# A seven-deep ring of row gathers on GpSimd: the next chunk's indices are copied ahead of the last gather of the present chunk

## The chip, the cores and the metric

The kernel runs on one core of one Trainium2 chip. The metric is the time of one execution on the device in microseconds (us). Shorter is better.

## The reference, cut to what matters

A graph of 100,000 nodes with 64 features each and 25,000 edges goes through four stages, each of which gathers the rows of the edges' source nodes and sums them per destination node. Cut to what is computed:

```python
def _L0_gnn_ref(x, edge_index, W1, b1, W2, b2, pool_w):   # 6 blocks of 2 layers
    for l in range(2):                                    # a layer, nodes in the edges and all others
        agg = jax.ops.segment_sum(ew * x[src], dst, num_segments=n_nodes)
        h = relu(concatenate([x, agg], -1) @ W1[bi, l] + b1[bi, l])
        x = x + h @ W2[bi, l] + b2[bi, l]
    # between blocks: keep the nodes with the highest scores (top_k), later put them back

x = layernorm(x + _L0_gnn_ref(...))
x = layernorm(x + _L1(x))     # segment_sum(relu(segment_sum(x[src], dst))[src], dst)
x = layernorm(x + _L2(x))     # two layers: relu([h, mean of h[src], mean of edge_attr] @ W + b)
x = layernorm(x + _L3(x))     # segment_sum(x[src] * norm * edge_weight, dst) * norm
```

## The kernel before

The kernel is written with one hand-made instruction stream per engine and with semaphores between them. The edges are 49 chunks of 512, called by `kk` (0 to 6, a body of the loop) and `u` (0 to 6, a chunk of that body; `UN` is 7). The features of the nodes at the edges stay in SBUF as columns (`X`); all other nodes go through the layers as 98 "dense" chunks, which SP loads, with their factors (`dense_factors`), from DRAM.

A layer needs, for every edge, the sum at its source node. The sums are made by a scan on DVE (L316), turned by PE (L336), stored as rows of a table in DRAM (`sums`, the `TAB` arrays) by ACT's queue, and then gathered back. The gather is GpSimd's (POOL in the profile): `gather` is one chunk of it. It waits until the chunk's slot of the ring is free (`turned`, which PE counts up when it has turned the chunk that was in the slot, seven chunks earlier), copies the 4 columns of indices of 128 edges each into the staging tile `IST`, counts up `idx_staged`, waits for that count, and issues 4 indirect DMAs (`TPC` is 4), each of which fetches 128 rows. `hold` is a wait followed by an increment that nobody reads. PE's `turn` (L386, L388) or `turn_wide` (L397) waits for the 4 gathers and for SP's own rows of the chunk, and turns them into columns in `pGA`; for `turn_wide` into `pGA` and `pSE`.

Seventeen calls of the gather loop, each 49 chunks, follow each other, with the time at which each begins in the profile: the first gathers from the input (`G_INIT`, 398 us), with three index lists and 12 gathers a chunk (4 rows of `x` by source, 4 by destination, 4 of the table `lookup` into `LKR`), beside the first layer's dense chunks. Twelve are the layers of the six blocks: the first layer of the first block, which has no dense chunks (1290 us), the second, also without them (1611 us), and ten with dense chunks (2248 to 7185 us). Then `G_L1A` (7424 us), `G_L1B` (7852 us), and two with rows of 128 numbers in place of 64, `G_R1` (8333 us) and `G_R2` (8654 us). A last stage (`G_FIN`) scatters and has another function. Between the calls POOL waits until the table is complete (`table_done`) or all engines meet at a barrier.

Of the kernel before, what the change touches and what calls it, by code (L numbers as in the profile page):

```python
# [36 lines left out]
TPC = COLS // P  # L37
ECH = -(-E // COLS)
EP = ECH * COLS
TILES = EP // P  # L40
UN = 7
# [17 lines left out]
def build(nc, x, src, dst, edge_attr, edge_weight, w1, b1, w2, b2, pool_w, r_w1, r_b1, r_w2, r_b2, out):  # L59
    with ExitStack() as ctx:  # L60
        def sb(name, shape, dt=F32):
            return ctx.enter_context(nc.sbuf_tensor(name, shape, dt))

        def sem(name):
            return ctx.enter_context(nc.semaphore(name))
# [92 lines left out]
        IST = sb("IST", [P, UN, 3, TPC], I32)  # L158
# [23 lines left out]
        turned = sem("rows_turned")  # L182
# [12 lines left out]
        idx_staged, lk_copied, x_saved = sem("idx_staged"), sem("lk_copied"), sem("x_saved")  # L195
# [15 lines left out]
        def hold(eng, s, v):  # L211

            eng.wait_ge(s, v)
            eng.sem_inc(tick, 1)
# [147 lines left out]
        def gather(pool, G, n_staged, kk, u, specs):  # L362


            j = G * ECH + kk * UN + u
            hold(pool, turned, j + 1)
            for n, (_, _, index) in enumerate(specs):
                ins = pool.tensor_copy(IST[:, u, n, :], index[:, bass.ds((kk * UN + u) * TPC, TPC)])  # L368
            ins.then_inc(idx_staged, 1)
            hold(pool, idx_staged, n_staged * ECH + kk * UN + u + 1)  # L370
            for n, (dest, table, _) in enumerate(specs):
                for t in range(TPC):
                    pool.indirect_dma_start(dest(u, t), None, table, bass.IndirectOffsetOnAxis(IST[:, u, n, t:t + 1], 0)).then_inc(rows_in[u], 16)  # L373

        def own_rows(sp, G, kk, u, table, g, ga=None):
# [555 lines left out]
        def _(pool):  # L931
# [15 lines left out]
            def first_rows(kk, u):  # L947
                hold(pool, lk_free, kk * UN + u + 1)
                gather(pool, G_INIT, 0, kk, u, [
                    (lambda u, t: GA[:, u, t, 0, :], x, SRCI), (lambda u, t: GA[:, u, t, 1, :], x, DSTI),  # L950
                    (lambda u, t: LKR[:, u, t, :], LK, SRCI)])
# [4 lines left out]
            def body(b, m, kk, fused, first, scored):  # L956
                for u in range(UN):
                    gather(pool, 2 * b + m + 1, 2 * b + m + 1, kk, u, [(lambda u, t: GA[:, u, t, 0, :], TAB[m], SUMI)])
            unet(pool, lambda S: None, lambda b, m: table_done(pool, 2 * b + m), body, lambda n: None, 4)
            barrier(pool, 8)  # L960
            table_done(pool, S_L1A)
            barrier(pool, 9)
            edge_bodies(pool, lambda kk, u: gather(pool, G_L1A, 13, kk, u, [(lambda u, t: GA[:, u, t, 0, :], TAB[0], SUMI)]))
            table_done(pool, S_L1B)
            edge_bodies(pool, lambda kk, u: gather(pool, G_L1B, 14, kk, u, [(lambda u, t: GA[:, u, t, 0, :], TAB[1], SUMI)]))
# [642 lines left out]
```

## Time and profile before

| | us |
|---|---|
| median of 3 runs | 10189.36 |
| lowest and highest | 10188.52 and 10191.99 |
| span of the profiled execution, first to last instruction | 9985.3 |
| busy: PE, DVE, POOL, ACT | 6924.5, 4597.8, 4407.0, 3091.9 |

The execution that was profiled has no time of its own on the list beside its span. The median is 204.1 us above that span, which is what lies around the profiled instructions. POOL's busy time counts the making of descriptors for an indirect DMA, not the travel of its rows.

### The profile page before, as it was taken

What the parts mean: (1) busy time and instruction counts of PE and PEld (TensorE: products, weight loads), DVE (VectorE), ACT (ScalarE), POOL (GpSimd) and SP (SyncE); (2) the same over time, 40 slices, a digit from 0 to 9 for tenths busy, and PEclk for the clock granted to TensorE, in tenths of its full rate; (3) what the DMA queues carried; (4) which work ended last, traced back from release to release, by engine and by line L of the source; (5) the groups of instructions that cost most, each with busy time, mean ns of one, the idle gap of its engine ahead of it and who ended that gap; (6) DMA issues with size and microseconds to landing.
All of it is one profiled execution on the core that took longest, in us unless ns stands there. A gap on an engine that the chain in (4) does not pass through costs nothing.

```text
span 9985.3 us, 129647 instructions
## 1 busy us (share of the span) xinstructions
PE 6924.5 (69%) x23020; PEld 3410.6 (34%) x23020; DVE 4597.8 (46%) x7227; ACT 3091.9 (31%) x6766; POOL 4407.0 (44%) x5109
## 2 busy tenths in 40 slices
PE   6677666518897159797878878898853255665973
PEld 1222232213332124343433333343441143334652
DVE  7522332274423765464555546553452242107662
ACT  0133222203343024343333333343330133334751
POOL 0277556405341034445454545454316165650556
PEclk9889879859998569898989889898965568986995
DMA  0144356338773088788788879788646488884541
GB/s 17 62 133 134 115 80 59 33 103 145 150 119 78 11 169 170 146 193 140 160 163 169 156 148 182 147 171 135 127 82 61 80 105 111 102 99 137 178 138 42
DMA packets 1582256, 1185.38 MB, mean 119 GB/s; under 512 B 1057505, under 2 KB 1170252, under 8 KB 1581882
## 3 DMA queue, kind: packets, MB, share of 16 engines
q0 software_dynamic: 125440, 134.09, 26.2%
q1 hardware_dynamic: 862834, 701.68, 24.9%
q10 hardware_dynamic: 593834, 348.05, 11.3%
q14 instruction: 105, 0.86, 0.0%
q8 instruction: 43, 0.70, 0.0%
HBM read 820.78 MB, written 370.02 MB: 119 GB/s over the span
## 4 chain that ended last, share of the span: by engine, by line
PE 38%; issue 17%; POOL 13%; DMA 10%; DVE 10%; SPq 6%; ACT 3%; ACTq 3%; DVEq 1%; POOLq 0%
POOL SCR L373 9%; DMA SCR<-dense_factors 6%; PE pH L406 4%; PE pH L407 4%; PE pDH L462 4%; PE pSE L470 4%; PE pDY L470 3%; PE pY L415 3%; PE pSC L462 3%; DVE SA L316 2%; PE pA L336 2%; POOL LKR L373 2%; PE pGA L388 1%; DMA SCR<-sums,IST 1%; SPq L898 1%
## 5 line engine op out<-in xcount | busy, mean ns | idle before, releaser
L373 POOL DMA_INDIRECT SCR<-sums,IST x2744 | 2799.6, 1020 | 1221.6 <-issue 662.6
L368 POOL COPY IST<-SUMI 128x4 int32 x784 | 187.6, 239 | 2983.8 <-DMA sums<-SAT 1511.5
L481 DVE SCALAR_TENSOR_TENSOR SCR<-pDY,WDD,SCR 128x512 f32<-128x512 f32 x588 | 441.5, 751 | 1908.7 <-PE pDY L470 1908.7
L336 PE MATMUL pA<-IDENT,SA 64*128 64x64 f32 x3528 | 479.5, 270 | 679.7 <-DVE SA L316 404.3
L388 PE MATMUL pGA<-IDENT,SCR 128*128 128x128 f32 x2940 | 513.6, 303 | 573.2 <-DMA SCR<-sums,IST 270.8
L462 PE MATMUL pDH<-SCR,WDD 128*128 128x512 f32 x1176 | 745.4, 719 | 232.9 <-DVE SCR L453 191.7
L421 ACT ACTIVATE sGA<-pGA 128x512 f32<-128x512 f32 x588 | 350.8, 597 | 1377.4 <-PE pGA L388 1253.5
L470 PE MATMUL pSE<-sDH,WDD 128*128 128x512 f32 x1176 | 636.6, 624 | 162.8 <-ACT sDH L476 162.8
L406 PE MATMUL pH<-X,WED 128*128 x1176 | 677.9, 660 | 75.1 <-ACT sGA L421 74.6
L388 PEld LDWEIGHTS pGA<-IDENT,SCR 128*128 128x128 f32 x2940 | 391.9, 156 | 942.0 <-issue 937.0
L336 PEld LDWEIGHTS pA<-IDENT,SA 64*128 64x128 f32 x3528 | 350.8, 169 | 1017.9 <-issue 1017.9
L432 DVE SCALAR_TENSOR_TENSOR X<-pY,WED,X 128x512 f32 x588 | 439.0, 747 | 516.0 <-PE pY L415 516.0
L470 PE MATMUL pDY<-sDH,WDD 128*128 128x512 f32 x1176 | 630.7, 618 | 51.6 <-ACT sDH L476 51.4
L462 PE MATMUL pSC<-SCR,WDD 128*128 128x512 f32 x1176 | 653.2, 639 | 0.0
L476 ACT ACTIVATE sDH<-pDH,WDD 128x512 f32<-128x512 f32 x588 | 403.7, 687 | 768.9 <-PE pDH L462 398.2
L415 PE MATMUL pY<-sH,WED 128*128 128x512 f32 x1176 | 623.2, 612 | 26.4 <-ACT sH L427 26.3
L407 PE MATMUL pH<-sGA,WED 128*128 128x512 f32 x1176 | 633.3, 621 | 0.0
L316 DVE TENSOR_TENSOR_SCAN SA<-SCR,SA,X 64x512 f32<-64x512 bf16 x343 | 437.6, 1276 | 322.6 <-ACT X L1078 259.3
L427 ACT ACTIVATE sH<-pH,WED 128x512 f32<-128x512 f32 x588 | 404.0, 687 | 566.0 <-PE pH L407 561.2
L481 DVE SCALAR_TENSOR_TENSOR SCR<-pSE,WDD,SCR 128x512 f32<-128x512 f32 x588 | 441.6, 751 | 269.8 <-PE pSE L470 216.4
L316 DVE TENSOR_TENSOR_SCAN SA<-SK,SA,ZT 64x512 f32<-64x512 bf16 x392 | 500.4, 1276 | 90.1 <-DVE ZT L308 90.1
L453 DVE TENSOR_TENSOR SCR<-SCR 128x512 f32<-128x512 f32 x490 | 336.1, 686 | 371.0 <-DMA SCR<-dense_factors 370.8
(258 smaller groups left out, 10701.2 us busy)
## 6 DMA issues: line engine op xcount, KB each, us to landing
dense_cols<-SCR ACTq DMA_DIRECT2D x588, 256.0 KB, 5.0
SCR<-dense_cols SPq DMA_DIRECT2D x588, 256.0 KB, 2.9
SCR<-edge_factors SPq DMA_DIRECT2D x980, 128.0 KB
SCR<-dense_factors SPq DMA_DIRECT2D x980, 128.0 KB
sums<-SAT ACTq DMA_DIRECT2D x735, 128.0 KB
SCR<-sums SPq DMA_DIRECT2D x735, 128.0 KB
SCR<-sums,IST POOLq DMA_INDIRECT x2744
SK<-keep_row SPq DMA_DIRECT2D x539, 64.0 KB
```

The costliest lines, as they stand in the source:

```text
L316: nc.vector.tensor_tensor_scan(SA[0:C, SLOT[u], :], factors(p, u)[0][0:C, :], data, SA[0:C, SLOT[u - 1], COLS - 1:COLS], ALU.mult, ALU.add ...
L336: ins = nc.tensor.transpose(pA[:, t * C:(t + 1) * C], SA[0:C, SLOT[u], t * P:(t + 1) * P], IDENT[0:C, 0:C])
L373: pool.indirect_dma_start(dest(u, t), None, table, bass.IndirectOffsetOnAxis(IST[:, u, n, t:t + 1], 0)).then_inc(rows_in[u], 16)
L388: ins = nc.tensor.transpose(pGA[:, t * P:(t + 1) * P], GA[:, u, t, :, :].rearrange("p g f -> p (g f)"), IDENT[:, :])
L406: nc.tensor.matmul(pH[:, :], WE[:, 0, :], X[:, cols(kk, u)], start=True, stop=False)
L407: nc.tensor.matmul(pH[:, :], WE[:, 1, :], sGA[:, :], start=False, stop=True).then_inc(eh_ready, 1)
L415: nc.tensor.matmul(pY[:, :], WE[:, 2, :], sH[:, :], start=True, stop=True).then_inc(ey_ready, 1)
L427: nc.scalar.activation(sH[:, :], pH[:, :], ACT.Relu, bias=BE[:, 0:1]).then_inc(eh_relu, 1)
L432: nc.vector.scalar_tensor_tensor(out=X[:, cols(kk, u)], in0=pY[:, :], scalar=BE[:, 1:2], in1=X[:, cols(kk, u)], op0=ALU.add, op1=ALU.add). ...
L462: nc.tensor.matmul(PDH[half][:, :], WD[:, half, 0, :], DX[:, u, :], start=True, stop=True).then_inc(dh_ready[half], 1)
L470: nc.tensor.matmul(PDY[half][:, :], WD[:, half, 2, :], SDH[half][:, :], start=True, stop=True).then_inc(dy_ready[half], 1)
L481: nc.vector.scalar_tensor_tensor(out=DX[:, u, :], in0=PDY[half][:, :], scalar=BD[:, half, 1:2], in1=DX[:, u, :], op0=ALU.add, op1=ALU.add) ...
```

## The change

Within a body of seven chunks, the copy of the indices of chunk `u + 1`, and the wait for its slot of the ring, are issued ahead of the last gather of chunk `u`. Chunk 0 of each body is staged as before. The wait for `idx_staged` stays where it was, ahead of the first gather of its chunk. The functions that call `gather` are unchanged.

```diff
         def gather(pool, G, n_staged, kk, u, specs):
 
 
-            j = G * ECH + kk * UN + u
-            hold(pool, turned, j + 1)
-            for n, (_, _, index) in enumerate(specs):
-                ins = pool.tensor_copy(IST[:, u, n, :], index[:, bass.ds((kk * UN + u) * TPC, TPC)])
-            ins.then_inc(idx_staged, 1)
+            def stage(w):
+                hold(pool, turned, G * ECH + kk * UN + w + 1)
+                for n, (_, _, index) in enumerate(specs):
+                    ins = pool.tensor_copy(IST[:, w, n, :], index[:, bass.ds((kk * UN + w) * TPC, TPC)])
+                ins.then_inc(idx_staged, 1)
+            if u == 0:
+                stage(0)
             hold(pool, idx_staged, n_staged * ECH + kk * UN + u + 1)
             for n, (dest, table, _) in enumerate(specs):
                 for t in range(TPC):
+                    if n == len(specs) - 1 and t == TPC - 1 and u + 1 < UN:
+                        stage(u + 1)
                     pool.indirect_dma_start(dest(u, t), None, table, bass.IndirectOffsetOnAxis(IST[:, u, n, t:t + 1], 0)).then_inc(rows_in[u], 16)
```

On POOL, in the loop of a layer of the network (`SUMI` holds the indices of the sums), this stood for two chunks before:

```order
L368 ISA [waits rows_turned]
L368 COPY IST<-SUMI 128x4
L373 DMA SCR<-sums,IST 128x64 [waits idx_staged]
L373 DMA SCR<-sums,IST 128x64 x3
L213 REGISTER_ALU
L368 ISA [waits rows_turned]
L368 COPY IST<-SUMI 128x4
L373 DMA SCR<-sums,IST 128x64 [waits idx_staged]
L373 DMA SCR<-sums,IST 128x64 x3
```

and this stands there now, for chunk 0 and the beginning of chunk 1:

```order
L368 ISA [waits rows_turned]
L368 COPY IST<-SUMI 128x4
L377 DMA SCR<-sums,IST 128x64 [waits idx_staged]
L377 DMA SCR<-sums,IST 128x64 x2
L213 REGISTER_ALU
L368 ISA [waits rows_turned]
L368 COPY IST<-SUMI 128x4
L377 DMA SCR<-sums,IST 128x64
L377 DMA SCR<-sums,IST 128x64 [waits idx_staged]
L377 DMA SCR<-sums,IST 128x64 x2
```

The copy with its wait for `rows_turned` (the semaphore `turned`) has moved up past one gather; that gather now stands between the copy and the first gather that waits for it.

On POOL, in the first call (`G_INIT`, three index lists), this stood at the end of a chunk before, from its last gathers on:

```order
L373 DMA LKR<-lookup,IST 128x2 x4
L213 REGISTER_ALU
L368 ISA [waits lk_free,rows_turned]
L368 COPY IST<-SRCI 128x4
L368 REGISTER_ALU
L368 COPY IST<-DSTI 128x4
L368 COPY IST<-SRCI 128x4
L373 DMA SCR<-in_x,IST 128x64 [waits idx_staged]
```

and this stands there now:

```order
L377 DMA LKR<-lookup,IST 128x2 x3
L213 REGISTER_ALU
L368 ISA [waits rows_turned]
L368 COPY IST<-SRCI 128x4
L368 REGISTER_ALU
L368 COPY IST<-DSTI 128x4
L368 COPY IST<-SRCI 128x4
L377 DMA LKR<-lookup,IST 128x2
L377 DMA SCR<-in_x,IST 128x64 [waits lk_free,idx_staged]
```

All three copies moved past the twelfth gather; the wait for `lk_free` (the slot of `LKR` has been read by DVE) stayed behind it.

## Rows read from the trace of the kernel before

**Rows 1.** The page: the span, and two groups of section 5.
```profile
span 9985.3 us, 129647 instructions
...
L373 POOL DMA_INDIRECT SCR<-sums,IST x2744 | 2799.6, 1020 | 1221.6 <-issue 662.6
L368 POOL COPY IST<-SUMI 128x4 int32 x784 | 187.6, 239 | 2983.8 <-DMA sums<-SAT 1511.5
```

**Rows 2.** Timeline of POOL in a layer: start, duration, [idle before and releaser].
```profile
4522.85 0.94 POOL L373 DMA_INDIRECT SCR<-sums,IST  x1 [0.30 <-issue]
4523.81 0.19 POOL L368 COPY IST<-SUMI 128x4 int32 x1
4524.80 0.97 POOL L373 DMA_INDIRECT SCR<-sums,IST  x1 [0.81 <-POOL IST L368]
4526.08 0.94 POOL L373 DMA_INDIRECT SCR<-sums,IST  x1 [0.30 <-issue]
4527.32 0.94 POOL L373 DMA_INDIRECT SCR<-sums,IST  x1 [0.30 <-issue]
4528.57 0.94 POOL L373 DMA_INDIRECT SCR<-sums,IST  x1 [0.30 <-issue]
```

**Rows 3.** Timeline of POOL in the first call.
```profile
606.62 0.20 POOL L368 COPY IST<-SRCI 128x4 int32 x1
...
606.88 0.18 POOL L368 COPY IST<-SRCI 128x4 int32 x1
607.87 0.97 POOL L373 DMA_INDIRECT SCR<-in_x,IST  x1 [0.82 <-POOL IST L368]
```

**Rows 4.** Chain, 395:1190, 1290:1600, 7425:7712, 8334:8643 and 8655:8948 us.
```profile
by line: POOL SCR L373 38.0%; issue 27.9%; POOL LKR L373 21.6%; POOL IST L368 2.6%; PE pDY L470 1.2%; PE pDH L462 1.0%; DMA lookup<-X 1.0%; DMA LKR<-lookup,IST 0.9%; PE pSE L470 0.9%; PE pSE L493 0.8%; PE pSC L462 0.6%; ACT sDH L476 0.6%; D
by line: POOL SCR L373 43.5%; issue 35.1%; DMA SCR<-sums,IST 6.7%; POOL IST L368 4.4%; PE pGA L388 1.9%; PE pY L415 1.8%; PE pH L406 1.0%; PE pH L407 0.8%; DMA SCR<-sums 0.8%; DVE SA L316 0.8%; POOLq L368 0.6%; DVE X L432 0.5%; ACT sH L427 
by line: POOL SCR L373 49.4%; issue 43.4%; POOL IST L368 3.4%; DMA SCR<-sums,IST 1.6%; POOLq L368 0.9%; POOLq L213 0.5%; POOLq L214 0.3%; PE pGA L386 0.3%; POOLq L649 0.2%
by line: POOL SCR L373 39.3%; issue 31.8%; DMA SCR<-sums_and_attrs,IST 13.2%; POOL IST L368 3.2%; PE pH L1256 2.4%; PE pH L1257 1.7%; ACT SAT L350 1.4%; PE pGA L397 1.2%; ACT sGA L1075 1.0%; PE pSE L397 0.9%; ACT sGR L1076 0.8%; POOLq L213 
by line: POOL SCR L373 41.8%; issue 36.6%; DMA SCR<-sums_and_attrs,IST 12.2%; POOL IST L368 2.8%; PE pGA L397 1.1%; PE pH L1256 1.0%; PE pSE L397 0.9%; POOLq L213 0.9%; PE pH L1254 0.8%; POOLq L368 0.8%; PE pH L1257 0.6%; POOLq L214 0.3%; A
```

**Rows 5.** Chain, 1611:1925 us, 2245:7190 us and 8008:8310 us.
```profile
by line: PE pY L415 17.3%; PE pH L406 17.1%; PE pY L505 15.5%; PE pH L407 14.0%; DVE X L432 11.4%; ACT sH L427 10.6%; issue 6.6%; DMA SCR<-sums,IST 2.3%; ACT sGA L421 1.4%; ACT QT L511 1.1%; DVEq L432 1.0%; POOL SCR L373 0.6%; ACTq L513 0.6
by line: DMA SCR<-dense_factors 11.8%; issue 8.8%; PE pH L406 7.6%; PE pDH L462 7.5%; PE pSE L470 7.4%; PE pH L407 6.9%; PE pDY L470 6.6%; PE pSC L462 6.0%; PE pY L415 5.5%; PE pGA L388 2.3%; PE pA L336 2.3%; SPq L286 1.6%; DMA SCR<-sums,IS
by line: issue 23.5%; ACTq L1065 21.2%; ACTq L354 5.7%; ACT SAT L350 5.5%; DMA SCR<-sums,IST 5.3%; POOL SCR L373 4.2%; PE pDH L535 4.1%; PE pGA L388 3.9%; DVE SMALL L546 3.5%; PE pDY L535 2.7%; ACT X L584 2.6%; PE pSC L579 2.5%; PE pA L336 
```

**Rows 6.** Waits of POOL, 2245:7190 us: total, times, longest.
```profile
POOL IST L368 <- PE pGA L388: 836.8, 309, 14.6
```

**Rows 7.** PE's waits for gathers: calls 1, 2, G_L1A, G_L1B, G_R1, G_R2.
```profile
PE pGA L388 <- DMA LKR<-lookup,IST: 34.8, 14, 6.2
PE pGA L388 <- DMA SCR<-sums,IST: 67.4, 31, 12.4
PE pGA L386 <- DMA SCR<-sums,IST: 134.5, 49, 11.7
PE pGA L388 <- DMA SCR<-sums,IST: 23.4, 9, 4.3
PE pGA L397 <- DMA SCR<-sums_and_attrs,IST: 74.2, 36, 16.4
PE pGA L397 <- DMA SCR<-sums_and_attrs,IST: 85.2, 45, 16.7
```

**Rows 8.** Windows of calls 2, G_R1 and G_R2; DMA share is the last but one.
```profile
1300.00:1590.00 290.00, 208.45 (x646) 92.57 (x644) 93.28 (x92) 77.14 (x139) 208.12 (x234) 0.87 0.62 72
...
8340.00:8630.00 290.00, 203.96 (x813) 102.68 (x814) 57.74 (x45) 116.00 (x309) 206.94 (x237) 0.95 0.95 113
8660.00:8930.00 270.00, 184.75 (x629) 86.42 (x630) 0.00 (x0) 79.06 (x134) 187.38 (x236) 0.94 0.94 89
```

## The prediction

> **What bounds the kernel now.** I read the page first, then the chain of work call by call, then the waits of PE and of POOL, and last the timeline of POOL by itself.
>
> The page [rows 1] shows what the change can reach: 784 copies of sums' indices in a span of 9985.3 us, mean 239 ns, and 2744 gathers behind them. Between a copy and the next gather the timeline [rows 2] shows POOL idle for 0.81 us, while one gather follows another after 0.30 us. The question is in which calls anybody waits for that.
>
> The chain splits the 17 calls of the gather loop in three. In five of them POOL's gathers, and the issue time between them, make up most of the chain [rows 4]: the first call (38.0% plus 21.6% plus 27.9% issue), the first layer (43.5% and 35.1%), G_L1A (49.4% and 43.4%), G_R1 and G_R2 (39.3% and 31.8%, 41.8% and 36.6%). There POOL works without a gap and PE waits for rows [rows 7]. In the other twelve it isn't so [rows 5]: the second layer's chain is PE, DVE and ACT with 0.6% POOL; that of the ten dense layers is dense factors, PE and issue; G_L1B's is ACT's queue, PE and DVE, with 4.2% POOL. In the dense layers the ring is full: 309 times POOL stood waiting for PE's turn of rows, 836.8 us in all [rows 6].
>
> **What a chunk costs on POOL, and what the change makes of it.** From rows 2 a chunk is the copy 0.19, the wait 0.81, the first gather 0.97, and three times 0.30 + 0.94: 5.69 us. In the changed order the copy runs between gathers three and four. Its round trip over the semaphore (0.81 us up to the start of a gather) then has the fourth gather's 0.30 + 0.94 = 1.24 us as cover, 0.43 us more than it needs; with that cover gone the 0.81 would come back. So the first gather of the next chunk should start like any other, 0.30 after its predecessor and 0.94 long.
>
> What the trace doesn't show is a gather right behind a copy with no wait between them. Bounds from the nearest rows: 0 us at best (a copy follows a gather at once, 4522.85 + 0.94 against 4523.81), and 0.81 at worst, if a gather always needs that long behind a copy. The nearest row is the gather behind a gather, for there too the predecessor is an instruction already queued and no semaphore lies between: I take 0.30. Then a chunk costs 4 x 1.24 + 0.19 = 5.15 us, 0.54 less; with 0 us 0.84 less, with 0.81 us 0.03 less. The first call's three copies (606.62 to 607.06, then 0.81 idle [rows 3]) move as one piece, so 0.54 there too.
>
> On this point the Trainium skill speaks: GPSIMD Engine Reference, section 2.1 (Instruction dispatch), says that completion of a Pool instruction holds up whoever waits on its semaphore but not the next Pool instruction. By it the gather isn't held behind the copy; the saving of 0.54 us or more stands, and the case of 0.03 falls. Rows 2 agree as far as they go, since the copy starts the moment the gather ends.
>
> Six of seven chunks are staged ahead, 42 per call: 42 x 0.54 = 22.7 us for a call that POOL alone paces.
>
> **Call by call.**
> - First call, first layer and G_L1A: PE waited for gathers 34.8, 67.4 and 134.5 us [rows 7], each more than 22.7, so PE has the slack to follow. For the first call it is tight, 5.0 us per body against 6 x 0.54 = 3.2. The DMA engines are at 0.62 in the first layer [rows 8]. 3 x 22.7 = 68.1 us.
> - G_R1 and G_R2: the DMA engines' share is 0.95 and 0.94 [rows 8], and PE's longest waits for rows are 16.4 and 16.7 us [rows 7], so rows land late. If the engines carry no more than a share of 1, the stages of some 300 and 285 us can shrink by at most 15 and 17 us; the least is 0. POOL's place on the chain speaks for a gain, the share against a full one. Middle of each: 7.5 and 8.5, together 16 us.
> - G_L1B: 4.2% of 302 us is POOL's gathers, 12.7 us, or 3.4 chunks at 3.8 us of gathers each. 3.4 x 0.54 = 2 us.
> - Second layer and ten dense layers: nothing in steady state, since PE (or the dense factors) sets the pace. But the first chunk's last gather now stands behind the next chunk's copy, and PE waits for that chunk at the start: 11 x 0.19 = 2 us lost.
> - The moved wait: in a full ring the fourth gather of a chunk is now queued behind the wait for the slot of the next, so it leaves one turn of PE later. PE needs that chunk six turns on, and a dense layer's turn comes every 9 us or so (49 in each of ten layers that with their starts fill 4945 us, less the top-k stages), some 50 us of cover. No cost. Without that cover, in a ring of two, PE would wait for each chunk. In the first five calls the slot is long free and the wait passes at once.
>
> For G_R1 and G_R2 a second page bears on the term. DMA: Bandwidth & Descriptors, section "Anatomy of one DMA", gives a gpsimd DMA about 2.0 us plus its bytes over 436 GB/s; for a gather of 128 rows of 512 bytes that is an estimate of 2.2 us, by which transfers would never hold these calls up, each would gain the full 22.7, and the kernel 113 us. The waits of up to 16.7 us in rows 7 contradict it for these crowded stretches, and I go by the rows.
>
> **Sum.** 68 + 16 + 2 - 2 = 84 us of the profiled execution, whose span is 9985.3; what lies around it, 204.1 us, doesn't change. Against the median: 10189.4 - 84 = 10105 us.
>
> **The rivals.**
> 1. Transfers never bind: G_R1 and G_R2 gain 22.7 each. For it: the chain gives DMA only 13.2% and 12.2% there. Against: a share of 0.95. 10189.4 - (5 x 22.7 + 2 - 2) = 10076 us. Chance 0.13.
> 2. No change: a gather behind a copy needs the 0.81 us anyway, because the idle time is the engine's change from one kind of work to the other. For it: every gather that follows a copy in the trace has it. Against: every one of these had the semaphore wait too, and that is counted as their releaser. 5 x 42 x 0.03 = 6 us, 10183 us. Chance 0.12.
> 3. Slower: at the start of each dense layer POOL fills the empty ring. It will issue 28 gathers in about 36 us where it took 40, just when SP's dense factors are on their way, and those loads head the chain of these layers with 11.8% of 4945 us, 584 us [rows 5]. If each of ten starts lost 10 us to them, the account is 84 - 100, 10205 us. It decides from 8.4 us per layer on. Against: a tenth more density in 40 us of a layer of some 430 can hardly cost more than the 4 us by which the issue is shortened. Chance 0.06.
> 4. A part only: PE or ACT becomes the next bound in the first call or the first layer (clear of POOL, PE's chain there has 5 us a body) and takes half of their gain: 10189.4 - 84 + 23 = 10128 us. Chance 0.14.
>
> The forecast itself: 0.55.
>
> **How the numbers follow.** 0.2% of this kernel (20 us) is about what a measurement tells from no change. The forecast and rivals 1 and 4 are faster: 0.82, less 0.01 for unnamed mishaps; no change 0.12; slower 0.07. The range reaches down past rival 1 for a gather that follows the copy in less than 0.30 (0.84 saved would give 5 x 35 = 176, 10013, which I leave out), to 10055, and up past rival 4 to 10170 for a gather behind the copy that costs 0.6. That leaves out rivals 2 and 3, 0.18 together.
>
> **What would show it.** In the changed kernel's timeline of POOL: gather, copy, a gather 0.3 behind the copy, and the next chunk's first gather again 0.3 behind its predecessor, with 5.15 us from chunk to chunk, 5.69 only at a body's start. The wait of gathers for the copy falls from 49 a call to about 7. G_L1A should shrink by 23 us, the second layer not at all. The prediction is wrong if the gather behind the copy starts 0.8 late, if PE's waits for gathers in the first call were already its only slack in other bodies, or if DMA share in G_R1 goes to 1 with no time gained.

## The result: slower by half a per cent

| | before | changed |
|---|---|---|
| median of 6 runs, us | 10191.39 | 10250.59 |
| lowest and highest | 10188.52, 10214.29 | 10225.73, 10263.70 |
| ratio, 95% interval | | 1.0049 (1.0029 to 1.0070) |

The forecast was 10105 us, with a range up to 10170. The measured time is above it.

One warning about the profiles comes first. The changed kernel's span, 10250.6 us, lies 1.7 us under the time of its own execution (10252.34). So only some 2 us lie around the instructions, and the 204 us that the text ahead of the prediction puts there aren't there: the profiled execution of the kernel before, with its span of 9985.3 us [rows 1], ran about 2% faster than the timed ones; why isn't on record. Both kernels were therefore profiled again, one after the other on one chip (the runs b0_before and a0_after below), and the calls are compared by those two.

**On POOL the change did what it says.** This is the timeline of POOL in the changed kernel at the start of G_L1A (start, duration, idle before and its releaser; it answers to [rows 2]):

```profile
7596.30 0.97 POOL L377 DMA_INDIRECT SCR<-sums,IST  x1 [0.81 <-POOL IST L368]
7597.58 0.94 POOL L377 DMA_INDIRECT SCR<-sums,IST  x1 [0.31 <-issue]
7598.83 0.94 POOL L377 DMA_INDIRECT SCR<-sums,IST  x1 [0.30 <-issue]
7599.78 0.19 POOL L368 COPY IST<-SUMI 128x4 int32 x1
7600.13 0.98 POOL L377 DMA_INDIRECT SCR<-sums,IST  x1 [0.16 <-POOL IST L368]
7601.41 0.94 POOL L377 DMA_INDIRECT SCR<-sums,IST  x1 [0.30 <-issue]
```

The copy stands between gathers three and four, the fourth starts 0.16 us behind it, and the next chunk's first gather 0.30 us behind its predecessor. From first gather to first gather it is 7601.41 - 7596.30 = 5.11 us, where it was 4524.80 - 4519.08 = 5.72 in another place of the kernel before (from this row and the third of [rows 2]):

```profile
4519.08 0.97 POOL L373 DMA_INDIRECT SCR<-sums,IST  x1 [0.81 <-POOL IST L368]
```

**But POOL no longer sets the pace.** The span and the two groups of [rows 1] read so in the changed kernel's page, with the shares of its chain between them:

```profile
span 10250.6 us, 129647 instructions
...
DMA SCR<-dense_factors 6%; PE pH L410 4%; PE pH L411 4%; PE pSE L474 4%; PE pDH L466 4%; PE pDY L474 4%; PE pY L419 3%; POOL SCR L377 3%; PE pSC L466 3%; DVE SA L316 3%; DMA SK<-keep_row 2%; PE pA L336 2%; PE pGA L392 2%; ACTq L354 1%; ACT SAT L350 1%
...
L377 POOL DMA_INDIRECT SCR<-sums,IST x2744 | 2838.4, 1034 | 943.4 <-issue 640.4
L368 POOL COPY IST<-SUMI 128x4 int32 x784 | 171.8, 219 | 3561.5 <-DMA sums<-SAT 1543.9
```

POOL's gathers idle 278 us less between each other (1221.6 to 943.4), and its copies 578 us more ahead of themselves (2983.8 to 3561.5): POOL is done sooner and then stands before a full ring, where it waits for PE's turns (L388, now L392) 1393.4 us in place of 963.2. New among the larger parts of the whole chain is a small load, `SK<-keep_row`, with 2%.

The two profiles of one chip, call by call, in us from a call's first gather to PE's last turn of it (worked out from the rows of each trace; the forecast was made against the first profile):

| call | before | changed | difference | forecast |
|---|---|---|---|---|
| first call | 785.3 | 760.5 | -24.8 | -22.7 |
| first layer | 303.9 | 323.3 | +19.4 | -22.7 |
| second layer | 314.3 | 336.7 | +22.4 | 0 |
| ten dense layers | 4335.5 | 4404.0 | +68.5 | +2 |
| G_L1A | 286.7 | 297.4 | +10.7 | -22.7 |
| G_L1B | 457.4 | 465.9 | +8.5 | -2 |
| G_R1 | 310.4 | 328.1 | +17.7 | -7.5 |
| G_R2 | 295.0 | 295.9 | +0.9 | -8.5 |
| sum | 7088.6 | 7211.9 | +123.3 | -84 |

What lies between the calls is the same within 2 us in sum. Only the first call behaves as forecast. Each column is one execution, and two rows are less certain than they look. The ten dense layers took 4358 us in e1 below, where they are as before, so some 20 of the 68.5 us may be chance; e11 settles the sign. G_R1 took about 326 us also in e5 and in e11 below, which leave this call at its old pace, on other chips; its +17.7 stands for this chip only, where e1 has 309 and e2, with the change, 332.

**Where a call's time goes: G_L1A.** In the kernel before, POOL led its chain with 49.4% [rows 4]. These are DVE's waits in this call, first in the kernel before on that chip, then in the changed one (total, times, longest):

```profile
DVE SA L316 <- PE pGA L386: 226.1, 48, 13.8
```
```profile
DVE SA L316 <- DMA SK<-keep_row: 169.8, 30, 11.6
DVE SA L316 <- PE pGA L390: 70.2, 18, 13.7
```

The scan had waited for gathered rows and now waits for its row of KEEP factors, a load of 64 KB that SP issues one or two chunks ahead, when a slot of `SK` is free. SP still issues it as soon as the scan two chunks back has ended, the only thing that it waits for in this call (48 waits of L214 for L316), but it lands too late: its median time from issue to landing is 9.4 us here, and 3.8 us in e8 below, where this call is paced as before:

```profile
SK<-keep_row SPq DMA_DIRECT2D x49, 64.0 KB, 9.4
```
```profile
SK<-keep_row SPq DMA_DIRECT2D x49, 64.0 KB, 3.8
```

The chain of the changed kernel's G_L1A says the same (the same chip):

```profile
by line: DMA SK<-keep_row 62.5%; DVE SA L316 10.3%; POOL SCR L377 9.4%; issue 7.4%; DMA SCR<-sums,IST 3.7%; PE pGA L390 3.1%; PE pA L336 1.8%; POOL IST L368 0.6%; SPq L282 0.4%; DVEq L315 0.3%; DVEq L312 0.2%; POOLq L368 0.2%; DVEq L314 0.1
```

What else changed in the call, the DMA queues show (packets, MB, share of 16 engines' time; q0 carries the gathers), before and then changed:

```profile
q0 software_dynamic: 6272, 6.44, 59.1%
q10 hardware_dynamic: 25325, 6.29, 9.8%
```
```profile
q0 software_dynamic: 6272, 6.44, 73.0%
q10 hardware_dynamic: 24816, 6.16, 9.2%
```

The same 6272 packets of gathered rows occupy the engines for 0.591 x 286 x 16 / 6272 = 0.43 us each before and for 0.730 x 298 x 16 / 6272 = 0.55 us each now. They are no more and no larger. But the longer packets don't explain the late landings by themselves. With this call at its old pace and length, e7 below (old order, three chunks ahead) has this row, and its scan never waits for keep_row:

```profile
q0 software_dynamic: 6272, 6.44, 71.3%
```

The first profile of the kernel before has 49.7% in the same call. So the share of the gathers varies between runs at the old pace by more than the change moves it, and a run at 71.3% has no wait for keep_row where one at 73.0% has 169.8 us of it.

**Where it goes: the second layer.** Its chain had been PE's [rows 5] and POOL paced nothing. In both kernels the turns of rows come every 5.9 us, but for the two around the start of a body, 10.0 and 4.3 us. In the changed kernel the first such pair is 21.2 and 10.7 us, at the seventh and eighth turn, soon after POOL has filled the empty ring; by the fourteenth turn 20 of the call's 22 us are lost. This is the chain there (start, duration):

```profile
1634.72 7.04 DMA edge_scores<-QT
...
1642.53 7.73 DMA edge_scores<-QT
...
1651.02 12.14 DMA edge_scores<-QT
...
1663.93 10.91 DMA edge_scores<-QT
```

A store of 4 KB, which ACT must see landed before it writes the next, takes 7 to 12 us; the kernel before has no such piece on its chain in this call. In the 25 us around it the gathers hold the engines for 83.2% (first row), and in the corresponding 25 us of the kernel before for 37.9%, with nearly as many packets:

```profile
q0 software_dynamic: 591, 0.61, 83.2%
```
```profile
q0 software_dynamic: 557, 0.57, 37.9%
```

The packets are as dense here as in the kernel before, since both have some 575 in 25 us, and take twice as long each. So long packets don't need dense ones at the same moment; what makes them long isn't shown.

That such a store should wait so long is more than a rule of the Trainium skill lets expect. Its page DMA: Bandwidth & Descriptors, section "Queues, rings and completion order", says that an engine serves its rings in turn, packet by packet; with gather packets of 0.55 us that would be an estimate of one or two of them ahead of a packet of the store. The trace doesn't agree, with its 7 to 12 us, and the trace decides. The section "Latency and other measured facts" of the same page of the Trainium skill states that an access of HBM takes much longer under high load than on average. That would make packets longer, but in bytes the load of this core was no higher: 53 GB/s in the changed G_L1A, 56 before. No run here separates HBM from the rings.

The stall has a second price. While PE waits for the stores, its granted clock falls. These are the 10 us at its end, in the changed kernel and in the kernel before (busy time of PE, PEld, DVE, ACT and POOL, then the clock, 0.50 being 1.2 GHz and 1.00 2.4 GHz, and the DMA share):

```profile
1670.00:1680.00 10.00, 3.92 (x9) 1.97 (x9) 0.00 (x0) 1.18 (x2) 4.74 (x6) 0.50 0.92 35
```
```profile
1670.00:1680.00 10.00, 8.26 (x24) 3.07 (x22) 0.75 (x1) 3.52 (x6) 7.36 (x9) 1.00 0.58 40
```

PE had been busy for 6.6 and 3.9 us of the two stretches of 10 us before it, and its pair of products at L410 then took 2.07 us where it takes 1.06 at 1.00.

**The first layer** loses in a third way. PE waits less for gathers, but longer for what SP fetches: its own rows of the chunk (`SCR<-sums`, 128 KB), which SP issues in turn with keep_row. First the kernel before, then the changed one:

```profile
PE pGA L388 <- DMA SCR<-sums,IST: 64.1, 28, 12.4
```
```profile
PE pGA L392 <- issue: 47.5, 21, 7.3
PE pGA L392 <- DMA SCR<-sums,IST: 16.7, 4, 12.5
PE pGA L392 <- DMA SCR<-sums: 11.6, 3, 6.7
```

For the 47.5 us the profile names no releaser; that they are SP's rows too is likely and not shown. Another 10 us are PE's own work, busy for 223.0 us in place of 212.7, at a granted clock of 0.82 in place of 0.87.

### The profile page after: what moved, and what is told of

Read it like the earlier page. It is cut to its first block, busy times and chain, and to the rows that moved or that the text cites. A ratio compares the mean times of both kernels' runs of the same rounds, so it can differ in the third digit from the quotient of the medians.

```text
span 10250.6 us, 129647 instructions
## 1 busy us (share of the span) xinstructions
PE 6931.1 (68%) x23020; PEld 3405.9 (33%) x23020; DVE 4597.6 (45%) x7227; ACT 3094.5 (30%) x6766; POOL 4424.6 (43%) x5109
## 4 chain that ended last, share of the span: by engine, by line
PE 40%; DMA 14%; issue 13%; DVE 10%; SPq 7%; POOL 6%; ACT 5%; ACTq 4%; DVEq 1%; another core or an unknown queue 0%; POOLq 0%
DMA SCR<-dense_factors 6%; PE pH L410 4%; PE pH L411 4%; PE pSE L474 4%; PE pDH L466 4%; PE pDY L474 4%; PE pY L419 3%; POOL SCR L377 3%; PE pSC L466 3%; DVE SA L316 3%; DMA SK<-keep_row 2%; PE pA L336 2%; PE pGA L392 2%; ACTq L354 1%; ACT SAT L350 1%
## 5 line engine op out<-in xcount | busy, mean ns | idle before, releaser
L377 POOL DMA_INDIRECT SCR<-sums,IST x2744 | 2838.4, 1034 | 943.4 <-issue 640.4
L368 POOL COPY IST<-SUMI 128x4 int32 x784 | 171.8, 219 | 3561.5 <-DMA sums<-SAT 1543.9
L392 PE MATMUL pGA<-IDENT,SCR 128*128 128x128 f32 x2940 | 511.6, 303 | 572.6 <-DMA SCR<-sums,IST 207.7
L410 PE MATMUL pH<-X,WED 128*128 x1176 | 682.1, 664 | 72.8 <-ACT sGA L425 72.3
L392 PEld LDWEIGHTS pGA<-IDENT,SCR 128*128 128x128 f32 x2940 | 392.3, 156 | 942.9 <-issue 938.6
L316 DVE TENSOR_TENSOR_SCAN SA<-SCR,SA,X 64x512 f32<-64x512 bf16 x343 | 437.2, 1275 | 360.1 <-ACT X L1082 248.0
L316 DVE TENSOR_TENSOR_SCAN SA<-SK,SA,ZT 64x512 f32<-64x512 bf16 x392 | 500.1, 1276 | 90.1 <-DVE ZT L308 90.1
## 6 DMA issues: line engine op xcount, KB each, us to landing
dense_cols<-SCR ACTq DMA_DIRECT2D x588, 256.0 KB
SCR<-dense_cols SPq DMA_DIRECT2D x588, 256.0 KB, 2.9
```

Of the source, the lines that this page charges most:

```text
L316: nc.vector.tensor_tensor_scan(SA[0:C, SLOT[u], :], factors(p, u)[0][0:C, :], data, SA[0:C, SLOT[u - 1], COLS - 1:COLS], ALU.mult, ALU.add ...
L392: ins = nc.tensor.transpose(pGA[:, t * P:(t + 1) * P], GA[:, u, t, :, :].rearrange("p g f -> p (g f)"), IDENT[:, :])
L410: nc.tensor.matmul(pH[:, :], WE[:, 0, :], X[:, cols(kk, u)], start=True, stop=False)
```

## The experiments

Two theories were on record from the start. **Crowding**: gathers issued at 5.1 us a chunk keep the DMA engines so occupied that small transfers issued just in time land late. **Moved wait**: the fourth gather is late because it now stands behind the wait for the next slot. All ratios are to the kernel before, on the same chip, with 95% intervals.

**b0_before and a0_after**, both kernels unchanged.

> The kernel before, unchanged, profiled on the same chip as the runs beside it. The changed kernel's time lies 1.7 us above the span of the same execution; the first profile of the kernel before had a span 204 us below its median. Both theories expect a time of 10190 us and now a span 1 to 2 us below it, so that the calls can be compared one by one: calls of the loop that take as long as in the first profile speak for a loss in the calls by the change, calls that are longer here speak for a first profile of an unusually short execution.

> The changed kernel, unchanged, profiled on the same chip. Expected 10250 us. Crowding theory (POOL's gathers run ahead to a full ring, the rings of the DMA engines stay full, and small loads that are issued just in time, KEEP's row above all, land late): in G_L1A the scan on DVE waits for keep_row again for over 100 us, and did not in the kernel before. Moved-wait theory (the fourth gather is held behind the wait for the next slot): PE waits for gathers for longer than in the kernel before.

Measured: 9971.82 and 10093.26 us in one execution each, with spans of 9970.1 and 10091.5. The table above is theirs. The times weren't 10190 and 10250, since this chip runs either kernel faster, but the calls of the kernel before are as long as in its first profile within some 10 us each, and in the changed kernel G_L1A's scan waits 169.8 us for keep_row. PE's waits for gathers fell where the moved wait would have made them grow: in G_L1A from 134.8 to 38.2 us.

**e1_first_call_only and e2_all_but_first** split the change.

```diff
-            if u == 0:
-                stage(0)
+            ahead = len(specs) == 3
+            if u == 0 or not ahead:
+                stage(u)
...
-                    if n == len(specs) - 1 and t == TPC - 1 and u + 1 < UN:
+                    if ahead and n == len(specs) - 1 and t == TPC - 1 and u + 1 < UN:
```

(e2: `len(specs) == 1`.)

> Indices are copied ahead in the first call alone (three index lists, 12 gathers a chunk); the other 16 calls are as before. Crowding theory: the first call keeps the 26 us that its profile shows, all others are as before: 10165 us, ratio 0.9974. A theory that the staging itself costs time elsewhere (code layout, another chip): 10190 or more.

> Indices are copied ahead in the 16 calls with one index list and not in the first call. Crowding theory: the whole loss and none of the gain, 10250 + 26 = 10276 us, ratio 1.0084. If the loss came from the first call's new timing for what follows, it would be at 10190.

Measured: 0.9973 (0.9958 to 0.9988) and 1.0127 (1.0106 to 1.0147). The first call keeps its gain by itself, 27 us. The loss of all the others is 127 us on this chip, more than the 86 that I expected from the first one.

**e3_lead3**: the changed order, with POOL held at most three chunks ahead.

```diff
-                hold(pool, turned, G * ECH + kk * UN + w + 1)
+                hold(pool, turned, G * ECH + kk * UN + w + (5 if len(specs) == 1 else 1))
```

> The changed order, and in the 16 calls with one index list the wait for a slot asks for four more turns, so that at most three chunks of gathers are under way where the ring allows seven. Crowding theory: without a full ring of outstanding gathers the small just-in-time loads land early again; the first call keeps its 25 us, the others are at or below the kernel before: ratio 0.990 to 1.000. Moved-wait theory: each fourth gather now waits for a turn nearly all the time, so the loss grows: 1.015 or more.

Measured: 0.9846 (0.9821 to 0.9871), below even my range for crowding. A wait that holds the fourth gather far more often made the kernel 1.5% faster, which the moved wait can't explain. The gain came from the dense layers (4232 us in sum); the first two layers stayed slow (313.3 and 326.8).

**e4_keep7**: the changed kernel with the rows of KEEP seven chunks ahead in G_L1A.

```diff
-S_L1A: "norm", S_R1: "dense",
+S_L1A: "norm", S_L1B: "dense", S_R1: "dense",
```

> The changed kernel, but in G_L1A the rows of KEEP are loaded up to seven chunks ahead into DX (unused there) in place of one or two chunks ahead into SK. Crowding theory: the scan no longer waits for them, G_L1A falls from 297 us to about 265 (POOL's 5.15 us a chunk) against 287 in the kernel before; all other calls as in the changed kernel: ratio 1.007. If instead G_L1A were held up by the gathers themselves it would stay at 290 to 300.

Measured: 1.0103 (1.0073 to 1.0133). G_L1A took 291.5 us and not 265: half of its loss came back and none of the gain. The keep_row wait is gone, and the chain of the call shows what came in its place:

```profile
by line: ACTq L354 43.3%; POOL SCR L377 19.9%; DMA SCR<-sums,IST 15.1%; issue 12.0%; ACT SAT L347 3.1%; PE pGA L390 1.9%; POOL IST L368 1.3%; DVE SA L316 1.3%; PE pA L336 1.1%; POOLq L368 0.3%; ACTq L345 0.3%; POOLq L214 0.2%; ACTq L653 0.1
```

L354 is ACT's store of the table, and 15.1% are the gathers' own landings, with gathers at 82.1% of the engines in the middle of the call. So it isn't one load that was issued too late. Other transfers are late too, and where one is cured the next comes up.

**e5_wait_only**: the wait moved, the copies left behind the gather.

```diff
             if u == 0:
-                stage(0)
+                slot(0)
+            stage(u)
...
-                        stage(u + 1)
+                        slot(u + 1)
```

Here `slot` is the `hold` alone and `stage` the copies.

> Only the wait for the next chunk's slot is moved ahead of the last gather; the copies stay behind it, as in the kernel before. Moved-wait theory: the loss is there without any gain, ratio 1.012 to 1.015. Crowding theory: POOL still needs 5.7 us a chunk, nothing changes: 1.000.

Measured: 1.0009 (0.9996 to 1.0022). The moved wait costs nothing that this run can tell, at most 0.2%.

**e6_paced and e9_paced6**: the changed order, slowed again by copies that nobody reads.

```diff
+                for k in range(4 if w and len(specs) == 1 else 0):
+                    ins = pool.tensor_copy(PACE[:, w, k, :], index[:, bass.ds((kk * UN + w) * TPC, TPC)])
                 ins.then_inc(idx_staged, 1)
```

(e9: six copies, of two columns each.)

> The changed order, and in the 16 calls with one index list four more copies of the same indices (into a tile nobody reads) behind each copy that is made ahead, about 0.13 us each, which bring POOL back from 5.15 to about 5.7 us a chunk. Crowding theory: pace alone matters, all these calls are as in the kernel before and the first call keeps 25 us: ratio 0.998. Moved-wait theory: order alone matters, the loss stays: 1.010 or more.

> The changed order with six extra copies (of two columns each, nobody reads them) behind each copy made ahead in place of four: about 5.7 us a chunk as in the kernel before, where four gave 5.55. If pace alone makes the loss, it is gone: ratio 0.998. If the order has a cost of its own beside the pace, the ratio stays at 1.003.

Measured: 1.0038 (1.0021 to 1.0056) with four copies, and 0.9951 (0.9932 to 0.9969) with six. Inside a body four made only 5.55 us a chunk, where the kernel before has 5.72, and left some of the loss. Six made 5.79. With them all of it is gone and the first call's gain stays, in the changed order. This is the experiment that isolates the pace: the same instructions in the same order, with work added to POOL that nobody needs, are faster by about 1.5% than without it, if the changed kernel, which was not timed on this chip, stands at the 0.9973 x 1.0127 = 1.010 of e1 and e2's chip. In G_L1A the gathers' share is back at the old level too (e9):

```profile
q0 software_dynamic: 6272, 6.44, 52.8%
```

**e7_old_order_lead3, e8_first_call_lead3, e10_first_call_lead2 and e12_first_call_lead1**: the limit with the old order (e7), and with indices ahead in the first call alone.

```diff
-            hold(pool, turned, j + 1)
+            hold(pool, turned, j + (5 if len(specs) == 1 else 1))
```

(In e8 as here; in e10 6 and in e12 7 in place of 5.)

> The kernel before with one number changed: in calls with one index list POOL may be at most three chunks ahead, not seven. If the gain of the run with the changed order and the same limit (ratio 0.985) was the limit's, this kernel has it too in the dense layers (about 110 us there) and has no loss in the first two layers: ratio 0.986 to 0.989. If the gain needed the changed order, it is at 1.000.

> As the run beside it, and the indices copied ahead in the first call alone. Crowding theory: the limit's gain and the first call's 25 us add up, and the 23 us that the denser gathers cost in the first two layers go: ratio 0.983, the fastest so far. Moved-wait theory says nothing else here.

> As the second run with a limit of two chunks ahead in place of three. A full ring of gathers is not what helps, so less crowding still in the dense layers, but PE now meets a chunk whose gathers were released only one turn earlier, and in the calls that POOL paces their latency of 4 to 10 us comes in: ratio 0.985 to 0.995, slower than with three.

> As the fastest run so far (ahead in the first call alone, limit of two chunks), with a limit of one: a chunk is gathered only when the one before it has been turned. Its round of 5 us of issue and 4 to 10 us of landing can no longer be hidden where a layer's turn comes every 6 us: the first two layers, G_L1A, G_R1 and G_R2 lose at least 4 us a chunk, some 49 x 4 x 5 = 980 us: ratio 1.07 or more. With the dense layers at 8 us a chunk it may be higher still.

Measured, with the ten dense layers in sum, and DVE's wait for dense factors in the whole network part:

| | chunks ahead | order | ratio | dense layers, us | wait for dense_factors, us |
|---|---|---|---|---|---|
| before (b0) | 7 | old | 1 | 4336 | 382.6 |
| changed (a0) | 7 | new | | 4404 | 429.0 |
| e2 | 7 | new but first call | 1.0127 | 4416 | 448.0 |
| e9 | 7 | new, paced | 0.9951 | 4371 | 354.6 |
| e7 | 3 | old | 0.9819 (0.9795 to 0.9843) | 4209 | 276.9 |
| e8 | 3 | new in first call | 0.9785 (0.9764 to 0.9805) | 4233 | 296.9 |
| e10 | 2 | new in first call | 0.9751 (0.9730 to 0.9772) | 4157 | 256.0 |
| e12 | 1 | new in first call | 1.2686 (1.2650 to 1.2723) | 5750 | 95.6 |

Three chunks ahead were enough with either order, and two are better still, which I had expected to be slower. With one, PE waits in nearly every chunk; I had the direction and not the size, 1.07, since I left out that the dense layers lose too. PE's wait in e12:

```profile
PE pGA L393 <- DMA SCR<-sums,IST: 2158.1, 568, 17.4
```

With one chunk ahead the dense factors are hardly waited for at all, though the kernel is slower.

The group of loads that stood at the head of the dense layers' chain [rows 5] shows best how late transfers follow the lead and the pace. These are the rows of DVE's multiplication that waits for the dense factors, in the kernel before, in the changed one, and in e10:

```profile
L453 DVE TENSOR_TENSOR SCR<-SCR 128x512 f32<-128x512 f32 x490 | 336.4, 687 | 383.0 <-DMA SCR<-dense_factors 382.6
```
```profile
L457 DVE TENSOR_TENSOR SCR<-SCR 128x512 f32<-128x512 f32 x490 | 336.2, 686 | 429.0 <-DMA SCR<-dense_factors 429.0
```
```profile
L458 DVE TENSOR_TENSOR SCR<-SCR 128x512 f32<-128x512 f32 x490 | 336.6, 687 | 256.4 <-DMA SCR<-dense_factors 256.0
```

e10 is the fastest version found: 9787.55 us against 10032.49 of the kernel before on the same chip.

Where in a dense layer it gains, the traces show. This is the time from a layer's first gather to PE's turns of rows, a mean of the ten layers, in us:

| | 7th turn | 14th turn | 49th, the last |
|---|---|---|---|
| before (b0) | 74.2 | 142.9 | 433.8 |
| first call only (e1) | 70.9 | 142.3 | 436.1 |
| changed (a0) | 82.5 | 145.3 | 440.7 |
| e2 | 83.5 | 145.8 | 441.9 |
| e7, 3 chunks, old order | 65.1 | 125.3 | 421.1 |
| e10, 2 chunks | 58.6 | 118.8 | 416.0 |

All of the gain of a smaller lead is there by the fourteenth turn, so it comes from a start at which fewer gathers are under way, and a little is lost again later. The changed kernel is some 10 us behind at the seventh turn, but only about 3 at the fourteenth and 6 at the end: about half of what it loses in a dense layer arises after the ring was filled.

**e11_dense_only**: indices ahead in the ten dense layers alone (`ahead = not isinstance(G, int) or 3 <= G <= 12`).

> Indices copied ahead in the ten dense layers alone, where POOL paces nothing. DVE waited for dense factors 382.6 us in the kernel before and 429.0 in the changed one. Crowding theory: POOL's faster refill of the ring delays those loads, the ten layers lose some 50 to 70 us as in the changed kernel: ratio 1.005 to 1.007. A theory by which only calls at POOL's pace lose: 1.000.

Measured: 1.0065 (1.0042 to 1.0087), with 443.1 us of waits for dense factors. About half of the loss of e2, which was measured on another chip, arises in layers where nobody waits for POOL in the steady state.

## Why the prediction was wrong, point by point

- **A gather behind a copy without a wait costs 0.30 us, bounds 0 and 0.81.** It costs 0.16. A chunk takes 5.11 us against 5.15 forecast. This step was right, and rival 2 (no change on POOL) falls.
- **The cover of the staged copy, 1.24 us against a round trip of 0.81.** Right: the next first gather starts 0.30 us behind its predecessor. The waits for the copy in G_L1A are still counted 49 times and not 7, because 0.16 us counts as one too, but they are 15.5 us in all where they were 39.2.
- **First call: 22.7 us.** Right: 24.8 between the two profiles, and 27 by e1's ratio. PE's waits for gathers there fell from 34.2 to 19.6 us, so its slack was enough.
- **First layer and G_L1A: 22.7 us each, because PE waited longer for gathers than that and the DMA engines stood at 0.62.** This step failed, and its failure is the main one. They lost 19.4 and 10.7 us. I asked whether PE could follow and took a DMA share of 0.62 [rows 8] for room. It is none for the small transfers. At the faster pace loads issued one or two chunks ahead come late (keep_row 169.8 us), and the share of all engines goes from 0.68 to 0.78 in the first layer and from 0.74 to 0.87 in G_L1A (the two profiles of one chip) with no byte more. That this share is the reason is not shown, as e7's 71.3% without a late load tells.
- **G_R1 and G_R2: 7.5 and 8.5 us, middle of 0 and a share of 1.** A loss was outside these bounds: +17.7 and +0.9 on this chip. The lower bound of nothing assumed that denser issue can't do harm. Rival 1 (both gain 22.7) falls too, and so does the other sum, by the formula for one DMA in the Trainium skill (DMA: Bandwidth & Descriptors, "Anatomy of one DMA").
- **G_L1B -2 us, second layer 0, dense layers +2.** +8.5, +22.4 and +68.5. This step failed too. I had put the cost of the start at the first chunk's last gather, 0.19 us, and taken it that a faster POOL changes no transfer but its own. In the second layer the refill of the ring is followed by stores that land late, and 20 of the 22 us are lost by the fourteenth turn. Rival 3 named this mechanism, with 10 us for each dense layer. The dense layers do lose, 6.5 us or so each by e11, but only about 3 of them by the fourteenth turn, so rival 3 has the mechanism for about half of it. It had a chance of 0.06, because I took it that 4 us less of issue could hardly cost more than 4 us.
- **The moved wait costs nothing.** Right within 0.2% (e5: 1.0009).
- **What lies around the profile, 204.1 us.** Wrong, as said above, though it entered the sum only as a constant.
- **Rival 4**, PE or ACT as the next bound taking half of the gain: in the first call nothing of the gain was lost, and in the first layer the next bound was late transfers and a lower granted clock of PE, which took more than the whole.

Open is why transfers land late, why a store of 4 KB waits for 7 to 12 us, and why packets take longer in some stretches than in others. The runs show that the loss follows POOL's pace and how far POOL may run ahead, not whether HBM or the engines' rings make it, and not by which path the busier engines delay a load. Open is also how much of the loss is late transfers and how much PE's lower clock behind them.

## What to carry to other kernels

An engine that issues gathers is a source of load as well as a pace. Before an idle time on it is removed, look at what else is on its DMA engines, above all at loads and stores that are issued one or two steps ahead or waited for before the next, and expect them to land later although their number doesn't change. Judge this by their time from issue to landing, not by the busy share of the engines. If a ring lets the gathers run far ahead of their reader, try a smaller lead first: here two chunks in place of seven gave 2.5%, of which 0.3% is the change in the one call that has room.

## What the runs showed of the hardware that was not expected

- The time that gathered packets take is no fixed cost. In G_L1A the same 6272 packets and 6.44 MB took 49.7%, 59.1%, 67.4% and 71.3% of the engines' time in four profiles with 5.7 us a chunk and a call of about 287 us (the first profile of the kernel before, b0, e5, e7), and 73.0% in the changed kernel. A share of 0.62 is no measure of the room at another pace.
- The edge is sharp. Between 5.55 us a chunk and 5.79 lies 0.9% of the kernel's time (1.0038 against 0.9951, measured on two chips, each against the kernel before on its own).
- Chips differ by more than the change: the same kernel took 10191 us on one and 9993 to 10037 on others, and the changed kernel lost 0.5% on the first and about 1.0% on another (0.9973 x 1.0127).
